# A fourth weight tile beside the first three while x is loaded, and a fifth in a third spare buffer

## The diff under test

Weight tile 3 is loaded after the first token tile of x instead of after the third, and it is multiplied with each token tile before the next one's turn: with the second and third token tile quarter by quarter beside the other three, with the first and the last behind them. Weight tile 4 is no longer loaded into a regular buffer once tile 0 has been used up, but into a third spare one, after the last token tile of x. This spare buffer lies where the tables `t_eL` and `t_a2` are made later, so ScalarE waits for the last matmul of tile 4 before it writes `t_eL`. The regular buffers take tiles 5 and 6 when tiles 1 and 0 are done. The small constant rows move behind the new buffer.

```diff
--- before.py
+++ after.py
@@ -144,7 +144,7 @@
     nw_s = f32v(O_C + 3648, 32)
     O_NEGA, O_DTB, O_DREP = O_STM, O_STM + 256, O_C + 3776
     O_XDT = O_C + 4032
-    crow = [f32v(O_XBC + 28672 + 256 * i, n, 0, 1) for i, n in enumerate((64, 64, 64, 4))]
+    crow = [f32v(O_XBC + 36864 + 256 * i, n, 0, 1) for i, n in enumerate((64, 64, 64, 4))]
     crep = [f32v(O_NEGA, 64), f32v(O_DTB, 64), f32v(O_DREP, 64), eb_rep]
     csrc = [(alog, 64), (dtb, 64), (dvec, 64), (ebias, 4)]
 
@@ -153,7 +153,7 @@
         return bfv(O_BIG + tt * 32768 + dc * 1024, 512)
 
     wbf = [bfv(O_W, 4096), bfv(O_W + 8192, 4096)]
-    w_extra = [bfv(O_XBC + 5 * 4096, 4096), bfv(O_XBC + 3 * 4096, 4096)]
+    w_extra = [bfv(O_XBC + 5 * 4096, 4096), bfv(O_XBC + 3 * 4096, 4096), bfv(O_XBC + 7 * 4096, 4096)]
     evac = [bfv(O_EVAC + 1024 * i, 512) for i in range(4)]
 
 
@@ -253,7 +253,7 @@
     d_row = [sem(f"d_row{i}") for i in range(4)]
     d_x = [[sem(f"d_x{i}{q}") for q in range(4)] for i in range(NT)]
     d_wdt, d_tst = sem("d_wdt"), sem("d_tst")
-    d_wx = [sem(f"d_wx{i}") for i in range(2)]
+    d_wx = [sem(f"d_wx{i}") for i in range(3)]
     d_w = [sem(f"d_w{i}") for i in range(2)]
     d_ev = [sem(f"d_ev{i}") for i in range(4)]
     d_tab = [sem(f"d_tab{i}") for i in range(2)]
@@ -316,24 +316,24 @@
     tiles += [("g", ic) for ic in gates]
 
 
-    order = [(i, it) for it in range(NT) for i in range(3)] + [(i, it) for i in range(3, 78) for it in range(NT)]
+    order = [(i, it) for it in range(NT) for i in range(4)] + [(i, it) for i in range(4, 78) for it in range(NT)]
     order += [(78, 0)] + [x for it in range(NT - 1) for x in ((78, it + 1), (79, it))] + [(79, NT - 1)]
     NM = len(order)
 
     bank = [PSE, PSG, PSB, PSC, PSD, PSF]
-    bank_of = [m % 6 if m < 3 * NT else m % 2 for m in range(NM)]
+    bank_of = [m % 6 if m < 4 * NT else m % 2 for m in range(NM)]
     before = {m: max((k for k in range(m) if bank_of[k] == bank_of[m]), default=None) for m in range(NM)}
 
     def wtile(i):
 
-        return w_extra[i - 2] if i in (2, 3) else wbf[i % 2]
+        return w_extra[i - 2] if i in (2, 3, 4) else wbf[i % 2]
 
     def w_sem(i):
-        return (d_wx[i - 2], 16) if i in (2, 3) else (d_w[i % 2], 16 * max(i // 2, 1))
+        return (d_wx[i - 2], 16) if i in (2, 3, 4) else (d_w[i % 2], 16 * (1 if i < 2 else (i - 1) // 2))
 
     def w_before(i):
 
-        return i - 4 if i < 6 else i - 2
+        return {5: 1, 6: 0}.get(i, i - 2)
 
     m_of = {key: m for m, key in enumerate(order)}
     m_last = {i: max(m_of[i, it] for it in range(NT)) for i in range(80)}
@@ -347,11 +347,14 @@
 
     t_first = 4.0 * (hbc_done[0] + 1)
     t_unit = [t_first + 14 + (4.0 * NM - t_first - 46) / NU * u for u in range(NU)]
-    steps = [(12.0 * it + 3 * r + i / 2, 0, ("mm", m_of[i, it], r)) for it in range(NT) for r in range(4)
-             for i in range(3)]
-    steps += [(4.0 * m + r, 0, ("mm", m, r)) for m in range(3 * NT, NM) for r in range(4)]
+    steps = []
+    for it in range(NT):
+        beside = 4 if 0 < it < NT - 1 else 3
+        steps += [(16.0 * it + beside * r + i / 2, 0, ("mm", m_of[i, it], r)) for r in range(4) for i in range(beside)]
+        steps += [(16.0 * it + 12 + r, 0, ("mm", m_of[i, it], r)) for i in range(beside, 4) for r in range(4)]
+    steps += [(4.0 * m + r, 0, ("mm", m, r)) for m in range(4 * NT, NM) for r in range(4)]
     steps += [(4.0 * m + 4, -1, ("ev", m)) for m in range(NM)]
-    steps += [(4.0 * m_last[w_before(i)] + 5, 1, ("w", i)) for i in range(4, 80)]
+    steps += [(4.0 * m_last[w_before(i)] + 5, 1, ("w", i)) for i in range(5, 80)]
     t_tab = 4.0 * (4 * NT + 1)
     steps += [(t_tab, 1, ("T0",)), (t_tab + 8, 1, ("T1",))]
     steps += [(t_tab + 12 + 2 * k, 1, ("E", k)) for k in range(NCH // 4)]
@@ -645,7 +648,7 @@
             elif kind == "T1":
                 e.wait_ge(VB.sem, VB.at(0, "a"))
                 e.wait_ge(a_dt, NT)
-                e.wait_ge(v_ev, 3 * NT)
+                e.wait_ge(v_ev, 4 * NT)
                 for w, ps in ((triu, (PSA, PSB)), (ones128, (PSC, PSD))):
                     for k in range(0, 8 * GW, 512):
                         mm = e.matmul(ps[k // 512][0:128, 0:512], w, t_a[:, k:k + 512], start=True, stop=True)
@@ -789,6 +792,7 @@
                 e.activation(t_s1, t_s1, AF.Ln).then_inc(AB.sem, 1)
             elif kind == "T1":
                 e.wait_ge(VB.sem, VB.at(0, "L"))
+                e.wait_ge(p_mm, m_last[4] + 1)
                 e.activation(t_eL, t_L, AF.Exp).then_inc(AB.sem, 1)
                 e.wait_ge(VB.sem, VB.at(0, "S"))
                 e.activation(t_eS, t_S, AF.Exp).then_inc(AB.sem, 1)
@@ -1152,8 +1156,10 @@
             if it == 0:
                 e.memset(zero, 0.0).then_inc(g_cst, 1)
                 e.memset(epsc, 1e-5).then_inc(g_cst, 1)
-            if it == NT - 2:
+            if it == 0:
                 load_tile(3)
+            if it == NT - 1:
+                load_tile(4)
         for kind, *n in steps:
             if kind == "w":
                 i, = n
```

## The computation

```python
def _L0_attn_ref(hidden_states, in_proj_w, ...):
    proj = jnp.einsum('bld,pd->blp', hidden_states, in_proj_w)
    gate = proj[..., :I]                      # 4096 columns: 32 weight tiles
    hbc = proj[..., I:I + CONV_DIM]           # 6144 columns: 48 weight tiles
    dt = proj[..., -H:]                       # 64 columns
    ...                                       # conv, silu
    dt_p = jax.nn.softplus(dt + dt_bias)
    dA = jnp.exp(dt_p * -jnp.exp(A_log))
    def step(state, inp):
        dA_t, dtx_t, B_t, C_t = inp
        state = state * dA_t[..., None, None] + dtx_t[..., None] * B_t[:, :, None, :]
        return (state, jnp.einsum('bhpn,bhn->bhp', state, C_t))
    ...                                       # group norm, times silu(gate)
    out = jnp.einsum('bli,di->bld', yn, out_proj_w)

x = _layernorm(x + _L0_attn_ref(x, ...))
x = _layernorm(x + _L0_ffn_ref(x, ...))       # x @ W_up.T plus a small routed LoRA term
```

## Where the time went without the edit

| what | value |
|---|---|
| three timed executions | 5065.81, 4662.29 and 5217.64 us; median 5065.81 us |
| profiled execution, its own time | 4612.12 us |
| span of its slowest core (core 3) | 4610.6 us |
| mean granted TensorE clock, core 3 | 0.983 |
| TensorE busy | 4399.1 us, 95% of the span |
| first and second of 40 slices, TensorE busy | 4 and 8 tenths |
| slices 3 to 20, TensorE busy | 9 tenths in each |
| VectorE, ScalarE, GpSimd busy | 50%, 32% and 37% |

### One profiled run, no edit

One profiled execution on the slowest core, in us unless ns is written; L12 is line 12 of the kernel. 1 busy time (PEld: TensorE's weight loads), 2 busy tenths in 40 slices (PEclk: granted clock), 3 DMA queues, 4 the chain that ended last, 5 costly groups with the idle time before them and its releaser, 6 DMA issues.

```text
span 4610.6 us, 72768 instructions; the slowest of 8 cores (4585.9 to 4610.6 us)
## 1 busy us (share of the span) xinstructions
PE 4399.1 (95%) x23412; PEld 2064.8 (45%) x23412; DVE 2324.6 (50%) x3493; ACT 1464.2 (32%) x2589; POOL 1701.9 (37%) x1617
## 2 busy tenths in 40 slices
PE   4899999999999999999999689999999999999896
PEld 2445444444444454444444234444444444433342
DVE  0156666767667767667675254433332333233344
ACT  0025455554554555555553221112121111100000
POOL 6013343443434434434433311114441444234355
PEclk9999999999999999999999799999999999999998
DMA  9645655665666565665533978858784767477786
GB/s 123 107 96 106 108 100 104 112 106 96 111 102 109 102 107 103 104 108 104 101 72 72 193 176 199 204 168 246 231 242 154 231 220 233 150 226 247 237 244 203
DMA packets 407023, 698.68 MB, mean 152 GB/s; under 512 B 121176, under 2 KB 256472, under 8 KB 373848
## 3 DMA queue, kind: packets, MB, share of 16 engines
q1 hardware_dynamic: 293656, 399.30, 31.0%
q0 software_dynamic: 48480, 177.26, 26.9%
q10 hardware_dynamic: 64512, 117.47, 7.2%
HBM read 667.66 MB, written 245.42 MB: 198 GB/s over the span
## 4 chain that ended last, share of the span: by engine, by line
PE 48%; DVE 16%; ACT 15%; issue 8%; DMA 4%; POOL 4%; SPq 3%; DVEq 1%; ACTq 1%; another core or an unknown queue 1%; POOLq 0%
PE PS L723 35%; PE PS L632 10%; DVE AR L976 9%; ACT L838 3%; ACT L813 3%; POOL AR L1214 3%; DMA AR<-wu_bf 2%; SPq L469 2%; ACT AR L773 2%; ACT AR L836 2%; DVE AR L1019 2%; DVE AR L1016 2%; DVE AR L1007 1%; ACT AR L822 1%; ACT AR L813 1%
## 5 line engine op out<-in xcount | busy, mean ns | idle before, releaser
L632 PE MATMUL PS<-AR 128*128 128x512 bf16 x10240 | 2265.1, 380 | 64.8 <-DMA AR<-xt 64.8
L723 PE MATMUL PS<-AR 128*128 128x512 bf16 x8192 | 1827.3, 383 | 48.5 <-DVE AR L1042 29.5
L632 PEld LDWEIGHTS PS<-AR 128*128 128x128 bf16 x10240 | 997.3, 98 | 1236.4 <-issue 85.1
L723 PEld LDWEIGHTS PS<-AR 128*128 128x128 bf16 x8192 | 795.5, 98 | 1045.1 <-issue 128.6
L1242 POOL TENSOR_TENSOR AR<-AR 128x512 f32<-128x512 f32 x248 | 365.7, 1475 | 1195.9 <-ACT AR L873 1195.9
L976 DVE SCALAR_TENSOR_TENSOR AR<-AR 128x256 f32<-128x256 bf16 x1152 | 714.8, 628 | 179.6 <-ACT AR L773 96.0
L1073 DVE TENSOR_TENSOR AR<-PS,AR 128x512 f32<-128x512 f32 x256 | 176.9, 691 | 1128.4 <-PE PS L723 1128.4
L873 ACT ACTIVATE AR<-AR 128x512 f32<-128x512 f32 x256 | 161.3, 630 | 1286.2 <-DVE AR L1073 1286.1
L1214 POOL TENSOR_TENSOR AR<-AR 128x512 f32<-128x512 f32 x128 | 162.0, 1266 | 834.6 <-DVE AR L1019 834.6
L914 DVE CAST AR<-PS 128x512 bf16<-128x512 f32 x320 | 218.1, 682 | 278.9 <-PE PS L632 278.8
L1185 POOL TENSOR_TENSOR AR<-AR 128x512 bf16<-128x512 bf16 x128 | 133.3, 1041 | 511.4 <-ACT AR L822 511.4
(11 more groups left out here) (121 smaller groups left out, 2931.0 us busy)
## 6 DMA issues: line engine op xcount, KB each, us to landing
AR<-wu_bf SPq DMA_DIRECT2D x96, 1024.0 KB, 6.5
AR<-win_t POOLq DMA_DIRECT2D x80, 1024.0 KB, 11.3
AR<-wo_bf SPq DMA_DIRECT2D x64, 1024.0 KB, 6.9
wo_bf<-wout_t POOLq DMA_DIRECT2D x32, 1024.0 KB, 18.0
wu_bf<-wup_t POOLq DMA_DIRECT2D x32, 1024.0 KB, 18.1
AR<-xt SPq DMA_DIRECT2D x128, 256.0 KB, 5.6
r_sp<-AR ACTq DMA_DIRECT2D x128, 256.0 KB, 5.6
AR<-r_sp SPq DMA_DIRECT2D x128, 256.0 KB, 6.3
```

What stands on the lines that cost most here:

```text
L632: mm = e.matmul(ps[0:128, 0:TT], wtile(i)[:, dc * 128:(dc + 1) * 128], xsl(it, dc), start=(dc == 0), stop=(dc == 31))
L723: mm = e.matmul(ps[0:128, 0:TT], w[:, dc * 128:(dc + 1) * 128], ysl(tt, dc), start=(dc == 0 and mat == 0), stop=(dc == 31))
```

## On the chip

The kernel needs nearly the same time, 0.30% less.

The kernel with the change took 4600.55 us (median of 30 executions), the kernel before 4640.41 us (median of 32). The ratio is 0.9970, 95% interval 0.9956 to 0.9984, so the change takes off 0.3%, about 14 us.

The account below looks back on a forecast made before the run. The arrival of x was taken to bound the kernel where the change acts. Of 20.8 us moved into waits, 3.9 us are lost and about 17 us stay; less 3.6 us of table wait, 13 us: 4662 to 4650 us, range 4585 to 5130 us.

Parts of the forecast that it names:

- Three turns of a weight tile, 20.8 us, move ahead of the last token tile of x: First stage, TensorE: three times 32 matmuls of 6.9 us run before the last token tile of x, 20.8 us in all.
- The load that moves ahead doesn't delay the last token tile of x: Loads of the first stage: weight tile 3 still comes ahead of the last token tile, whose arrival stays at 156.6 us.
- TensorE comes out of the last token tile 3.9 us later, so 17 us stay: End of x: the last token tile's dt ends near 188 us instead of 184.4 us, leaving about 17 us.
- this 8 us: Second token tile of x: it comes some 8 us later, its second quarter at about 106 us instead of 98.2 us.
- The new wait of ScalarE, for the space that the fifth tile still holds, costs 3.6 us: First table write: ScalarE waits for tile 4's last matmul, so the matmuls at 246.94 us come 3.6 us later.
- The sum, 13 us: Whole change: the gain left after the later last token tile and the new table wait, 13 us or 0.3%.
- The time, 4650 us: Whole kernel: 4650 us, forecast from the undisturbed timed execution of 4662 us; within 2% had chance 0.92.
- The forecast way to the other side: Last token tile of x: the moved load delays it by 8 us, the table wait stays, time about 4670 us.

## Review

### Why the prediction was right, and where two of its sizes were not

**The main cause.** TensorE waited for x in the first stage, 26.4 us in the mean of the cores behind its first matmul on x, and multiplying a fourth weight tile with the first three token tiles puts work there that stood behind x before. These waits fell to 12.9 us. With that half of the change alone the recurrence began at 279.3 us instead of 298.6 us, 19.3 us earlier, and the kernel took 0.9954 of the time before (0.9930 to 0.9978). With the other half alone, the fifth tile in space that a table needs, it took 1.0019 (0.9995 to 1.0043), with the recurrence (the step behind the tables) 5.5 us further from the first table matmuls than before. Together they begin it 13.3 us earlier, and the time fell by the ratio 0.9970 (0.9956 to 0.9984).

**Three turns of a weight tile, 20.8 us, move ahead of the last token tile of x: right.** After the last dt matmuls 136 matmuls are left where 232 stood.

**The load that moves ahead doesn't delay the last token tile of x: right.** With the load alone moved and its tile multiplied where it was, the last dt matmuls began at 177.6 us against 178.2 us, and those of the second and third token tile 6 us later.

**TensorE comes out of the last token tile 3.9 us later, so 17 us stay: right mechanism, size too small.** It was 1.8 us (dt at 180.0 instead of 178.2 us), and 18.9 us stayed at the first table matmuls. The forecast let the second token tile come 8 us later behind the moved load and TensorE work without a gap from there on. That tile's dt came 6.2 us later (120.7 instead of 114.5 us), and 6.3 us later with the load alone moved, so this 8 us is the mis-sized term.

The waits alone don't make up the 18.9 us. From the first matmul on x to the first table matmul, less the waits, the same work took 160.2 us before and 155.3 us after (232.0 - 45.4 - 26.4 and 213.1 - 44.8 - 12.9, before rounding). So 13.5 us fewer waits, 4.9 us faster matmuls and a start 0.5 us earlier make the 18.9 us: part of the matmuls before ran slow behind their waits. The windows of TensorE, 125 to 160 us, show the speed; first the kernel before (core 3), then the kernel after (core 7), with the granted clock as the third number from the end:

```profile
125.00:160.00 35.00, 24.27 (x216) 12.22 (x214) 2.07 (x3) 0.37 (x1) 0.00 (x0) 0.90 1.10 158
```

```profile
125.00:160.00 35.00, 35.00 (x324) 18.78 (x321) 2.82 (x5) 0.74 (x2) 0.00 (x0) 1.00 1.11 166
```

Before, all eight cores stood at 0.85 to 0.90 there, after the change all at 1.00.

**The new wait of ScalarE, for the space that the fifth tile still holds, costs 3.6 us: mis-sized too.** The wait of the first F matmuls (running sums of the decay), which need the last of these tables, grew by 3.5 us, as worked out from the order of the instructions, but its cost was 5.6 us. Behind it the granted clock was 0.55 (on core 7, where it had been 1.00 before the wait), and the matmuls there took about 2 us longer in the mean of the cores. With the fifth tile in other space the wait was 0.39 us, the clock behind it 1.00, and the last F matmuls, which end this chain, came 25.7 us after the first table matmuls, as before, instead of 31.3 us.

**The sum, 13 us: right, and partly by luck.** It was 13.3 us at the recurrence. The gain was 1.9 us larger than forecast, since the second token tile came 6 us later and not 8, and the cost 2 us larger, since the wait was priced by its length without the slow matmuls behind it. The two misses have different causes, and that they cancelled is luck.

**The time, 4650 us: inside its range, 49 us above the measured 4600.55 us.** The range, 4585 to 5130 us, was wide enough to say little. The starting point was off and not the step: the lowest of three timed executions before, 4662 us, was taken for a typical one, though the profiled execution had taken 4612.12 us; the lowest of 32 was 4603.87 us.

**The forecast way to the other side,** a last token tile delayed by the moved load with the time near 4670 us, didn't come about. Its price didn't follow from the forecast's own terms either: of 20.8 us, 8 us of delay and 3.6 us for the table wait would have left a gain of 9 us, not a loss of 8 us.

### What to carry to other kernels

When one engine waits for a long stream of data, give it work there that needs only what has landed already, and read from the waits how much fits. Here 20.8 us of work moved ahead brought 18.9 us, with the bytes ahead of the last piece unchanged. Price a wait of TensorE with the matmuls behind it: here 3.5 us more idle time cost 5.6 us. And weigh the parts of a change by themselves: the buffer for the fifth tile bought no wait (tile 4 came in time without it) and cost more than 5 us, since its space belonged to a table on the path.

### What the runs showed of the hardware

On the core shown (core 7), TensorE's granted clock was 1.00 before one wait of 3.93 us, 0.55 in the 3 us from 229 us on, and 1.00 again from 236 us on; 8 float32 matmuls took 2.05 us there instead of 1.13 us. With the wait at 0.39 us the clock stayed at 1.00. While x arrived, waits of up to 7.4 us each that summed to 26.4 us went with 4.9 us more working time for the same matmuls than waits that summed to 12.9 us.

A weight load of 1024 KB landed in 20.8 us in median in the first 240 us of the kernel before, with x streaming for most of it. In the run with the fourth tile alone, behind x, it landed in 8.1 us, and the next one, issued 1.4 us later, in 13.6 us (core 5).
